# A two-layer decoder: weights of a cross attention multiplied together ahead, its keys and values made in another phase

### What does this kernel compute?

```python
# layer 0: attention (16 heads of 8), cross attention (8 heads of 16), 64 routed experts (top 6) + shared expert
# layer 1: attention (16 heads of 64), cross attention (below), nested attention (8 heads of 16)
q = (x @ Wq).reshape(b, n, h, d).transpose(0, 2, 1, 3)            # Wq 128 x 1024
k = (context @ Wk).reshape(b, -1, h, d).transpose(0, 2, 1, 3)     # Wk 96 x 1024
v = (context @ Wv).reshape(b, -1, h, d).transpose(0, 2, 1, 3)     # Wv 96 x 1024
attn = jax.nn.softmax(jnp.einsum('bhid,bhjd->bhij', q, k) * scale, axis=-1)
out = jnp.einsum('bhij,bhjd->bhid', attn, v).transpose(0, 2, 1, 3).reshape(b, n, h * d)
return out @ Wo + bo                                              # Wo 1024 x 128
# shared expert of layer 0, over all tokens
z = silu(xf @ ws1.T) * (xf @ ws3.T) @ ws2.T
```

### Which lines change?

Layer 1's cross attention is computed with products of its weights. Once, inside phase one, the kernel makes for every head Wq Wk' and Wv Wo (`tables`). In phase one each iteration multiplies them with the contexts of two sequences (steps `KA` and `VW`) and stores the results, 128 x 1024 each per sequence, in DRAM (`ad`, `vd`). Phase three loads them one iteration ahead (`load_fold`). The tokens themselves take the queries' place, the scores come from `a_x`, and the probabilities, once divided by their sums, are multiplied with `vw_x` by the output projection's step; the steps `Q`, `C`, `K` and `V` of this attention and its products of probabilities and values are gone. The tokens of the router stay on chip (`tokens_t`) for the shared expert, which takes a sequence per step; the loads around the experts have other places, and the interleaving is a new one.

```diff
     elif a is L1X:
-        out = st("Q", 0, 1) + st("C", 0) + st("Q", 2, 3) + st("S", 0) + st("C", 1) + st("S", 1)
+        out = st("S", 0, 1)
...
+def fold_steps():
+    return [("KA", "X", 0, i) for i in range(4)] + [("VW", "X", s, i) for s in AB for i in range(2)]
...
-                      + tail_steps(L1, s, context_steps(L1X, s))
+                      + tail_steps(L1, s, [("CK", L1X, s, 0)])
...
# TensorE: scores by queries (for the maximum)
-                        for c in range(4 * which, 4 * which + 4):
-                            for u in range(2):
-                                r, o = slice(64 * u, 64 * u + 64), 256 * t + (c % 4) * CTX
-                                last = mm(banks[:, u, o:o + CTX], qb[s][r, c, 128 * t:128 * t + 128], kxb[s][r, c, :],
-                                          start=(t == 0 and c % 4 == 0), stop=True, skip_group_check=True)
+                        last = mm(banks[:, t, :], xb[s][:, 128 * t:128 * t + 128], a_xb[s][:, 512 * which:512 * which + 512],
+                                  start=True, stop=True)
...
# TensorE: scores by keys (for the exponential)
-                    where = ((0, 0, 0), (1, 0, 1), (0, 1, 1), (1, 1, 0))
-                    for gg in range(2):
-                        cols = slice(256 * gg, 256 * gg + 256)
-                        for u, x, w in where:
-                            r, o, h = slice(64 * u, 64 * u + 64), slice(64 * w, 64 * w + 64), 4 * (2 * g + gg) + 2 * x + u
-                            mm(banks[o, x, cols], sel_h[r, h, 0:CTX], shift[s][r, 0, :],
-                               start=(gg == 0), stop=False, skip_group_check=True)
-                    for gg in range(2):
-                        cols = slice(256 * gg, 256 * gg + 256)
-                        for u, x, w in where:
-                            r, o, c = slice(64 * u, 64 * u + 64), slice(64 * w, 64 * w + 64), 2 * (2 * g + gg) + x
-                            last = mm(banks[o, x, cols], kx[s][r, c, :], qt[s][r, c, :],
-                                      start=False, stop=True, skip_group_check=True)
+                    chunks = [(4 * g + 2 * gg + x, banks[:, gg, 256 * x:256 * x + 256], x) for gg in range(2) for x in range(2)]
+                    for c, cols, x in chunks:
+                        both = flat(sel_h[:, 2 * c:2 * c + 2, :])[:, CTX:CTX + 128]
+                        mm(cols, both, shift_big[s], start=(x == 0), stop=False, skip_group_check=True)
+                    for c, cols, x in chunks:
+                        last = mm(cols, a_x[s][:, 128 * c:128 * c + 128], xt_x[s], start=False, stop=True,
+                                  skip_group_check=True)
...
# TensorE: output projection
+                            if a is L1:
+                                heads = qt[s][:, u, t * 128:(t + 1) * 128]
+                            else:
+                                heads = prob[s][:, u // 2, 256 * (u % 2) + 128 * t:256 * (u % 2) + 128 * t + 128]
...
+            elif kind == "KA":
+                for n in range(4):
+                    last = mm(bank[:, 128 * n:128 * n + 128], fold_of(4 * step[3] + n), flat(ctx_f[:, :, :]),
+                              start=True, stop=True)
...
+            elif kind == "VW":
+                for u in AB:
+                    last = mm(bank[64 * u:64 * u + 64, :].rearrange("p (c o) -> p c o", c=4), ctx_f[:, s, :], fold_v[u][:, c, :],
+                              start=True, stop=True)
...
# ScalarE
-                    last = copy(flat(kx[s]), bank[:, :])
...
-                    last = copy(flat(vx[s][:, :, :]), bank[:, :])
...
+            elif kind == "KA":
+                if step[3] == 0 and not v.first():
+                    act.wait_ge(y.fold_kept, v.at(128, 0))
+                act.wait_ge(*v.filled(step))
+                copy(stages[step[3]].rearrange("p (s h k) -> p h s k", s=2, h=4),
+                     v.bank(step).rearrange("p (h s k) -> p h s k", h=4, s=2)).then_inc(v.free(step), 1)
+            elif kind == "VW":
+                if (s, step[3]) == (0, 0):
+                    act.wait_ge(y.fold_kept, v.at(128, 64))
+                act.wait_ge(*v.filled(step))
+                copy(stages[2 * s + step[3]], v.bank(step)).then_inc(v.free(step), 1)
...
# VectorE
-                    nc.vector.tensor_copy(flat(kxb[s][:, :, :]), flat(kx[s])).then_inc(y.k16[s], 1)
+                    nc.vector.tensor_copy(a_xb[s], a_x[s]).then_inc(y.k16[s], 1)
...
+        def load_fold(sp, seq, s):
+            sp.dma_start(a_x[s], ad[bass.ds(seq * D, D), :]).then_inc(p3.fold_in[s], 16)
+            sp.dma_start(flat(vw_x[s]), vd[bass.ds(seq * D, D), :]).then_inc(p3.fold_in[s], 16)
...
# experts: order of the steps
-            out = [("merge", 0), ("F1", 0), ("F1", 1), ("slots", 0)] + shared(10)
+            out = [("F1", 0), ("merge", 0)] + shared(1) + [("slots", 0)] + shared(4)
...
-        wide3 = [(w1_qkv, "L1_Wqkv"), (b1_v, "b1_v"), (w1x_k, "L1_Wk"), (w1x_v, "L1_Wv"), (w1_o, "L1_Wout"),
-                 (w1x_q, "L1_Wq"), (w1x_o, "L1_Wo")]
+        wide3 = [(w1_qkv, "L1_Wqkv"), (b1_v, "b1_v"), (w1_o, "L1_Wout")]
...
+        tables = [("turn", raw, turned, i) for raw, turned in ((raw_k, turned_k), (raw_q, turned_q), (raw_v, turned_v)) for i in AB]
+        tables += [("keys", None, None, i) for i in range(4)] + [("values", None, u, i) for u in AB for i in AB]
```

More of the change, by code:

```diff
@@ L102, in phase1_streams @@
                         + ([("RL", "R", s, i) for i in range(4)] if s == 1 else []))
-    return [main(s) for s in AB] + [cross(s) for s in AB] + [router(s) for s in AB]
+    return [main(s) for s in AB] + [cross(s) for s in AB] + [router(s) for s in AB] + [fold_steps()]
 def early_steps(s):
@@ L135, in interleaved @@
     for turn in turns.split():
-        k = "ABCDEF".index(turn[0])
+        k = "ABCDEFG".index(turn[0])
         for _ in range(int(turn[1:] or 1)):
@@ L322, in decoder_program @@
         x_out = pair("x_out", [128, 2, D])
-        ctx_t = pair("ctx_t", [DC, 2, CTX])
+        ctx_rows = pair("ctx_t", [128, 2, CTX])
+        ctx_t = [t[0:DC, :, :] for t in ctx_rows]
+        ctx_f = sb("ctx_f", [DC, 2, CTX])
         qt = pair("qt", [128, 8, T])
@@ L397, in decoder_program @@
         r_maskt = [t[:, 480:608].bitcast(BF16) for t in r_part]
-        r_xt = [t[:, :, :].rearrange("p t d -> p (t d)") for t in x_out]
+        tokens_t = [w_late[:, E * FI + T * n:E * FI + T * n + T] for n in range(11)] + [t[:, :] for t in xt_nested]
+        tokens_t += [flat(t[:, :, :]) for t in (x3_in[0], x_out[0], x_out[1])]
         token_key = x3_in[1][:, :, :].rearrange("p t d -> p (t d)")
@@ L533, in attn, with q_cast @@
             def attn(self, a, s):
[L534 to L539, removed]
+                first = lambda x: ("XT" if x is L1X else "Q", x, s, 0)
+                return self.count([first(x) for x in LAYERS[self.tag]], first(a))
+            def q_cast(self, a, s):
+                cast = lambda x: ("XT" if x is L1X else "C", x, s, 0)
+                return self.count([cast(x) for x in LAYERS[self.tag]], cast(a))
             def k_cast(self, a):
@@ L558, in before, with tokens @@
                 return View(self.tag, self.it - 1, self.later)
+            def tokens(self, s):
+                return tokens_t[2 * (self.it + self.later) + s]
             def once(self):
@@ L862, in tensor_step @@
                 values, turned = ("V", a, s, 3 if a is L1 else 0), step in turned_steps[v.tag]
-                if g == 0 and not (a is L1X and v.follows(step, values, 2)):
+                if g == 0 and a is not L1X:
                     pe.wait_ge(*v.drained(values))
@@ L896, in tensor_step @@
                 elif a is L1X:
-                    n = 1 if g == 0 else 0
                     d_fill = ("P", a, s, 0), 0
[L899 to L922, removed]
-                                rows, o = slice(64 * r, 64 * r + 64), slice(64 * w, 64 * w + 64)
-                                last = mm(v.bank(step, n + x)[o, cols], vx[s][rows, 2 * (2 * g + gg) + x, :],
-                                          prob[s][rows, 2 * g + x, cols], start=(gg == 0), stop=True,
-                                          skip_group_check=True)
-                                if gg == 1 and (x, w) in ((0, 1), (1, 0)):
-                                    last.then_inc(v.full(step, n + x), 1)
@@ new lines, in tensor_step @@
+                    if g == 0:
+                        pe.wait_ge(*v.may_fill(*d_fill))
+                    sums = v.bank(*d_fill)
+                    for gg in range(2):
+                        for t in range(2):
+                            for x in range(2):
+                                r, c = 64 * t + 32 * x, 256 * x + 128 * t
+                                last = mm(sums[r:r + 32, 0:128], ones_x[:, 2 * g + gg, :],
+                                          prob[s][:, 2 * g + gg, c:c + 128],
+                                          start=(g == 0 and gg == 0), stop=(g == 1 and gg == 1))
```

(87 more changed lines are left out.)

278 lines of the change are left out of this document (140 added, 138 removed).

### What did one profiled run look like?

The page is one execution under the profiler, slowest core; times in us unless marked ns, Lnnn a source line. Parts: engine busy times, 40 slices in busy tenths (PEclk is TensorE's granted clock), DMA queues, the critical chain, the costliest instruction groups (busy, mean ns, idle before and its releaser), DMA issues.

```text
span 1913.7 us, 45217 instructions
## 1 busy us (share of the span) xinstructions
PE 1671.3 (87%) x19224; PEld 1100.6 (58%) x19224; DVE 1117.3 (58%) x2310; ACT 897.2 (47%) x1641; POOL 232.7 (12%) x392
## 2 busy tenths in 40 slices
PE   4788888788759679999999999999999999999986
PEld 2454444544448536765665665765665665665663
DVE  6477777677564452674575465476466367367253
ACT  1455445444412134455455465465456465365452
POOL 0110011001027300110110010010011011011011
PEclk9999789888769879999999999999999999999997
DMA  7400000000068410100100000000000000000000
GB/s 270 178 17 28 22 20 23 22 28 3 15 148 107 151 39 3 35 2 13 37 1 13 25 12 13 20 18 13 20 18 13 19 19 12 3 2 7 2 2 6
DMA packets 51303, 66.95 MB, mean 35 GB/s; under 512 B 6599, under 2 KB 41905, under 8 KB 50243
## 3 DMA queue, kind: packets, MB, share of 16 engines
q1 hardware_dynamic: 47971, 60.23, 9.6%
q0 software_dynamic: 2560, 3.46, 2.1%
q10 hardware_dynamic: 576, 0.39, 0.1%
HBM read 41.73 MB, written 24.12 MB: 34 GB/s over the span
## 4 chain that ended last, share of the span: by engine, by line
PE 61%; DVE 22%; ACT 7%; issue 4%; DMA 2%; POOL 2%; SPq 0%; DVEq 0%; ACTq 0%; PEldq 0%; POOLq 0%
PE psum L998 6%; PE psum L789 6%; PE psum L617 5%; PE psum L891 5%; DVE peak L1279 4%; PE psum L632 3%; PE psum L646 3%; ACT prob L1155 3%; PE psum L878 3%; DVE w_shared L1279 2%; PE psum L784 2%; PE psum L849 2%; PE psum L924 2%; DVE kx L1405 2%; DVE kx L1401 2%
## 5 line engine op out<-in xcount | busy, mean ns | idle before, releaser
L1155 ACT ACTIVATE prob<-psum 128x1024 f32<-128x1024 f32 (+1 forms) x352 | 322.5, 944 | 231.6 <-PE psum L832 79.1
L1279 DVE TENSOR_REDUCE w_shared<-psum 128x4 bf16<-128x1024 f32 x128 | 153.8, 1224 | 132.1 <-PE psum L686 69.6
L1279 DVE TENSOR_REDUCE peak<-psum 128x4 bf16<-128x1024 f32 (+1 forms) x160 | 189.8, 1217 | 28.2 <-PE psum L733 15.9
L1308 DVE TENSOR_TENSOR qt<-qt,psum 128x1024 f32<-128x1024 f32 x64 | 77.1, 1216 | 135.6 <-PE psum L978 135.6
L1452 POOL TENSOR_TENSOR rstd<-moments,eps 128x2 f32<-128x2 f32 x64 | 15.3, 239 | 1014.1 <-DVE moments L1196 1014.1
L617 PE MATMUL psum<-xt,w_late 128*128 128x256 f32 x512 | 133.2, 397 | 1.4 <-PEq L1051 0.6
L789 PE MATMUL psum<-qt,kt 64*128 64x256 f32 x1024 | 131.5, 376 | 0.0
L998 PE MATMUL psum<-w_late,qt 128*128 128x128 f32 x1024 | 127.1, 280 | 0.1
L998 PEld LDWEIGHTS psum<-w_late,qt 128*128 128x128 f32 x1024 | 121.4, 194 | 7.0 <-issue 6.0
L891 PE MATMUL psum<-prob,v_big 128*64 128x256 f32 x1024 | 124.3, 385 | 0.2 <-issue 0.2
L617 PEld LDWEIGHTS psum<-xt,w_late 128*128 128x128 f32 x512 | 92.3, 194 | 25.8 <-issue 9.8
(11 more groups left out here) (289 smaller groups left out, 3154.8 us busy)
## 6 DMA issues: line engine op xcount, KB each, us to landing
zd<-kx SPq DMA_DIRECT2D x24, 512.0 KB, 5.8
union<-zd SPq DMA_DIRECT2D x16, 768.0 KB, 4.3
xg<-union SPq DMA_DIRECT2D x16, 192.0 KB, 2.0
w_late<-in_w1T SPq DMA_DIRECT2D x1, 2816.0 KB, 12.2
kt<-in_w2T SPq DMA_DIRECT2D x4, 704.0 KB
union<-in_x SPq DMA_DIRECT2D x16, 128.0 KB, 2.2
union<-in_xT SPq DMA_DIRECT2D x16, 128.0 KB, 2.2
xtd<-x_out SPq DMA_DIRECT2D x16, 128.0 KB, 2.0
```

The costliest lines, as they stand in the source:

```text
L1155: nc.scalar.activation(prob_of[a][s][:, slot + 2 * i:slot + 2 * i + 2, 0:n], v.pair(step, i)[:, :, 0:n], ACT.Exp, scale=a.scale).then_inc( ...
L1279: nc.vector.tensor_reduce(dst, src, axis=AX.X, op=ALU.max).then_inc(v.free(step), 1)
L1308: tt(unit, unit, flat(v.pair(step)), ALU.mult).then_inc(v.free(step), 1)
```

### How fast was the old version?

| what | us |
|---|---|
| median of 3 runs | 1904.32 (1900.61 to 1914.39) |
| the profiled execution, and its span | 1915.56, 1913.7 |
| TensorE busy, share of the span | 1671.3, 87% |
| VectorE busy | 1117.3, 58% |
| ScalarE busy | 897.2, 47% |
| GpSimd busy | 232.7, 12% |
| TensorE busy in 240 to 300 us (phase one) | 49.27 of 60 |
| TensorE busy in 520 to 560 us (merging of the lists) | 16.22 of 40 |
| TensorE busy in 640 to 680 us (before phase three) | 14.54 of 40 |
| TensorE busy in 1300 to 1450 us (phase three) | 143.57 of 150 |

### Did it help?

Faster: a run takes 3.5% less time than it did.

The changed kernel takes 1843.04 us in the median of ten runs (1832.39 to 1849.48), the kernel before 1908.66 us (1900.61 to 1918.42, ten runs): a ratio of 0.9647, 95% interval 0.962 to 0.9674, so 3.5% faster. The profiled executions take 1843.13 and 1915.56 us.

What follows compares the result with a forecast made beforehand. The prediction took phase three to be bound by TensorE. It summed 1904 - 128 (phase three) + 40 (phase one) + 12 (tables) - 20 (between the phases) = 1808 us, and predicted 1806 us, range 1770 to 1845.

Steps and rivals of the forecast that it cites:

- start of 1904 us: Whole kernel: the time before the change from which the forecast's terms were added and subtracted, 1904 us.
- Net -16 us per iteration of phase three: Phase three: 25.2 us of matmuls removed, 8.7 us of transposed scores added; over eight iterations -128 us.
- let the bf16 matmuls cancel: Phase three, layer 1's cross attention: bf16 scores and shifts about cancel, so they add nothing to the net.
- twin of the same size: Phase three: second row of the removed values' matmuls, counted as large as the first, 2.1 us per iteration.
- I take 5 us of the 12 as visible: Phase one: new matmuls take 12 us per iteration, 5 show, the rest fills TensorE's idle time; +40 us in all.
- a danger for phase three: Phase three, in the slower case: the new order leaves TensorE 6 us more idle per iteration, +48 us.
- +12 us: Phase one: fourteen one-time table steps, passing between TensorE and ScalarE in turn, add 12 us.
- -20 us: Between the phases: fewer late weights and earlier loads give back most of TensorE's 24.2 us wait, -20 us.
- The strongest way to the other side: Whole kernel, slower case: phase one +160 us, phase three gains only 80, the 24.2 us wait stays; 1996 us.

### Why was the prediction right, and where its terms were off?

**The outcome and its main cause.** The kernel is 3.5% faster (1908.66 to 1843.04 us), and the main cause is fewer matmuls in phase three, where TensorE sets the pace. An iteration there fell from 149.0 to 141.9 us while TensorE's busy time fell from 142.6 to 132.3, and 65.3 of the 72.4 us by which the two profiled spans differ lie in phase three. With eight f32 matmuls of 128x128 by 256 columns per sequence put back, as many as the removed query projection had, the iteration went to 149.0 us again and the kernel to 1895.2 us. That so much of this gain is left rests on phase one: its new matmuls and the one-time tables didn't lengthen it (532.0 us against 533.3, up to the router's store in its last iteration), because its steps stand in a new order. With the old order that stretch took 559.6 us and the kernel 1863.1.

**The forecast.** It said 1806 us with a range of 1770 to 1845, and faster by over 1% at 0.95. The direction and the reason were right; the time lies 2 us inside the range's upper end. From its own start of 1904 us the forecast gain was 98 us; the measured one is 66. Its terms were off in both directions, and that the sum still fell inside the range is in part luck.

**"Net -16 us per iteration of phase three": right mechanism, more than twice too large.** The forecast took out 25.2 us of matmuls, put 8.7 us of scores in, let the bf16 matmuls cancel and rounded 16.5 to 16. It was 7.0 us. Three things make up the 9 us, in TensorE time of one iteration:

- 3.3 us were never there. The values' matmuls, which come in pairs, were priced at 2.1 us and a "twin of the same size". Both rows do say 2.1, but the twins run at the same time, each into its own half of PSUM's partitions; this is how they stand in TensorE's timeline of the kernel before:

```profile
1353.76 0.64 PE L652 MATMUL psum<-w_late,ctx_t 96*64 96x512 f32 x1
1353.76 0.64 PE L653 MATMUL psum<-w_late,ctx_t 96*64 96x512 f32 x1
```

  The Trainium skill, "TensorEngine Tiling (Array Packing)", section Key Properties, says that different tiles can execute weight loads and matmuls in parallel; the trace agrees, with both starting at 1353.76. With every stretch of time given to one instruction only, the removed matmuls held 23.2 us of TensorE and the added ones 10.5, a net 12.7. By this count the pairs make 2.2 us of the difference, and the bf16 scores and shifts 1.3: they don't cancel, 2.3 us of them went and 3.6 came. A group's busy time also contains the ends of its neighbours' matmuls, but on both sides of the sum: the other removed f32 matmuls held 18.9 us in place of 21.0, the added ones 7.0 in place of 8.7, which makes 0.4 us; the rounding takes 0.5 back.
- 2.4 us went to the clock: TensorE was busy 132.3 us, where the 12.7 us less would have left 129.9. Once per iteration the changed kernel has 3.4 or 6.8 us at the lower of the two clock levels, 1.2 GHz, just behind four waits for VectorE that lie within 14 us; the kernel before has none in these iterations. Over the five iterations that is a mean granted clock of 0.98, or up to 2.7 us lost in each. The four waits in TensorE's timeline, with the idle time before each entry in brackets:

```profile
1390.08 0.44 PE L631 MATMUL psum<-ident,x_norm 128*128 128x128 f32 x2 [0.84 <-DVE x_norm L1211]
...
1399.15 0.44 PE L958 MATMUL psum<-ident,vx 128*128 128x128 f32 x2 [0.94 <-DVE vx L1318]
...
1400.28 0.39 PE L748 MATMUL psum<-kb,qb 32*128 32x512 bf16 x2 [0.37 <-DVE peak L1281]
...
1402.54 0.30 PE L770 MATMUL psum<-neg_ident,peak 128*32 128x128 bf16 x8 [1.28 <-DVE peak L1281]
```

  The lower clock sets in at 1403.6 (the granted clock from there to 1407.0 is 0.51). With twelve bf16 matmuls that nobody reads in three of the waits the stretch was gone, an iteration took 140.6 us and the kernel 1833.1, 10 us less (12 by the ratios to the kernel before). So of the 2.4 us that the clock took from TensorE, 1.3 came back in the iteration; the waits grew by the rest. The iterations of the changed kernel say the same: 141.3 and 141.6 us with 3.4 us at the lower clock, 141.9 to 142.6 with 6.8. The Trainium skill, "TensorE: Matmul & The Clock Gate", section Part 1, says that the default state is the throttled one and that activity releases it; that the useless matmuls gave time back agrees with it.
- 3.3 us are new idle time (6.4 to 9.7 us per iteration). The changed kernel's order has its waits in other places; the largest, over five iterations, are these (waits of TensorE, us in total, times, longest):

```profile
PE psum L770 <- DVE peak L1281: 6.4, 5, 1.3
PE psum L631 <- DVE x_in L1332: 6.3, 5, 1.6
PE psum L631 <- DVE x_norm L1211: 6.2, 10, 0.8
```

  They are waits for VectorE, whose work hasn't changed (86.0 us per iteration). That they come from TensorE having less to put between is argued, not shown, and whether another order would remove them wasn't tried.

**"I take 5 us of the 12 as visible", +40 us in phase one: wrong.** The forecast priced the new matmuls of phase one at 12 us per iteration and let 5 of them show. Phase one got no longer at all: an iteration went from 61.4 to 58.6 us. Two errors stand behind it, and a third in what was left out (next paragraph). The work was 8.8 us of TensorE time, not 12, again because pairs of 512 columns that run together were counted as two. And its price is small: with short bf16 matmuls in its place in the changed kernel, which takes 5.7 of the 8.8 us out, an iteration took 57.8 us, 0.8 less. Added to the kernel before, the same matmuls cost 1.4 us in the five iterations compared, where TensorE's clock rose from 0.88 to 0.95, and 21 us over the whole phase, 2.6 per iteration; that is half of the 40 us forecast. It went into idle time and into stretches at the lower clock, as the forecast had said it might; it went there for the larger part.

**What the forecast left out: the new order of phase one is worth 4 us per iteration.** It named the new interleaving only as a danger for phase three. With the steps of phase one in their old order, the changed kernel took 62.7 us per iteration and 1863.1 us in all, about 22 us more. The saving shows with and without the new work (61.4 against 57.8 us without, 62.9 against 58.6 with), and at the old order the clock was 0.98 as well, so it is neither the work nor the clock. It is less waiting of TensorE (5.7 us idle per iteration against 8.9), and for both engines that read its results: over five iterations 14.7 us for VectorE against 23.7 in the old order, and 7.7 for ScalarE against 18.3. The largest single one, for the heads divided by their sums, was 11.1 us in the old order and 1.1 in the new one for the same tile (and 5.3 for its sibling).

**"+12 us" for the one-time tables: the size fits, but the tables alone weren't measured.** The first store of the router's rows came at 125.3 us instead of 112.8. That stretch also holds the first iteration's new matmuls; added to the kernel before without any tables, they moved this store by 6.0 us, to 118.8.

**"-20 us" between the phases: it was -6.** The wait for phase three's first tokens fell from 24.2 to 16.1 us. The forecast held that fewer late weights and earlier loads would shorten it, and expected most of the wait back. The load of the routed experts' results was issued at 664.2 us, and at 651.8 in the changed kernel. In the kernel before, the late weights stand ahead of it in the queue, but so do stores of the shared expert's results, one of which took 9.7 us to land; and in the changed kernel the last scatter of the routed results, for which the load has to wait, went out 10.0 us earlier too (the scatters' first and last start, before and after):

```profile
L1793 POOL DMA_INDIRECT zd<-qt,x_tok x32: 982/982/1759, 599.8 to 656.9; - x32
L1806 POOL DMA_INDIRECT zd<-qt,x_tok x32: 981/982/1019, 597.4 to 646.9; - x32
```

So what the late weights alone gave isn't shown. In the changed kernel the load landed only at 663.4 us, since the change puts 2 MB of stored keys and values in front of it. With these 2 MB behind the load VectorE's wait for the load fell from 7.5 to 1.4 us and TensorE's from 16.1 to 11.7. What the last 11.7 us consist of was not taken apart.

The sum came near because the errors had opposite signs: phase three gave 65 us in place of 128, phase one with the tables cost nothing in place of 52, and the stretch between the phases gave 6 in place of 20. The strongest way to the other side had named extra idle time in phase three, which came at half the 6 us it spoke of, and phase one slowed by 20 us per iteration, which didn't come.

### What carries over to other kernels?

Price a matmul by the time it adds to its engine, not by its group's busy time: look at the timeline whether neighbours start together before two rows are added. Work moved from a phase where TensorE is 96% busy into one where it is 83% busy at a clock of 0.88 cost under a third of its own time (21 us over the phase for 8 times 8.8 in the kernel before, 0.8 for 5.7 per iteration in the changed one); but after the move each stage must be looked at anew, for the relieved one can gather waits and lose its full clock, which here cost 10 to 12 us of the gain. Where every engine runs a fixed list of steps, the order of the list is a term of its own: it was worth 4 us of 62 per iteration.

### What was not expected of the hardware?

TensorE busy 93% of the time (132.3 of 141.9 us) still fell to the lower clock once per iteration, behind four waits of 3.4 us together within 14 us; three waits filled with matmuls brought 1.00 back. And more instructions took less time: with 12 matmuls of 2.9 us added per iteration TensorE's busy time grew by only 0.4 us, and the iteration shrank by 1.3.
